# Flamingo block on one core: the first stage in a new order, with weight loads on ScalarE's queue

### What does this kernel compute?

```python
def reference(x, ctx, mask, g_xattn, g_ffn, Wq, bq, Wk, bk, Wv, bv, Wo, bo, w_gate, w_up, w_down):
    # x: (8, 512, 512), ctx: (8, 77, 512), mask: (8, 1, 512, 77), all float32 or int32
    x = x + tanh(g_xattn[0]) * attention(layernorm(x), ctx, ctx, mask)    # 16 heads of 32
    x = x + tanh(g_ffn[0]) * swiglu(layernorm(x))                          # hidden 1536
    return x

def attention(query, key, value, mask):
    q, k, v = heads(query @ Wq + bq), heads(key @ Wk + bk), heads(value @ Wv + bv)
    scores = einsum('bhqd,bhkd->bhqk', q, k) / sqrt(32)
    probs = softmax(where(mask == 0, -1e9, scores))
    return join(einsum('bhqk,bhkd->bhqd', probs, v)) @ Wo + bo

def swiglu(x):    # w_gate, w_up: (1536, 512), w_down: (512, 1536), int32 in -127..127
    wg, wu, wd = w_gate / 127, w_up / 127, w_down / 127
    return (silu(x @ wg.T) * (x @ wu.T)) @ wd.T
```

### Which lines change?

The column products for Wq's group of maxima are issued between the two key halves, and the high layernorm parts on ScalarE ahead of Wq's split. VectorE makes the low layernorm parts ahead of the query and key scales. Wg and Wu are loaded from ScalarE's queue once the biases have landed, and no longer from SyncE's queue behind the layernorm transposes. The first keys are put in their blocks by eight DMAs and no longer by ScalarE. The maxima of Wg and Wu are taken in quarters, as Wd's were. The values of batch 0 move into the slots, and the tables are set anew.

```diff
--- before.py
+++ after.py
@@ -61,7 +61,6 @@
 SLOTS = G_SLOTS + TT
 SCORE_SLOT = [-1, 2, 5, 8]
 TURN_SLOT = [4, 7, 10, 13]
-SCORE_SLOT_0 = [-1, 1, 5, 8]
 HALF = B // 2
 
 
@@ -76,13 +75,14 @@
 
 
 
-V_STEPS = {0: 1, 1: 2, 2: 3, 4: 4, 5: 5, 7: 6, 8: 7}
-LARGEST_STEPS = {3: [(WU, 0)], 4: [(WO, 0)], 8: [(WD, 0)], 9: [(WD, 1)], 10: [(WD, 2)], 11: [(WD, 3)]}
-SCALE_STEPS = {4: [WU], 5: [WO], 12: [WD]}
-SPLIT_STEPS = {1: [(WG, 2)], 2: [(WG, 3)], 4: [(WU, 0)], 5: [(WU, 1), (WU, 2)], 6: [(WU, 3)], 7: [(WO, 0)],
-               12: [(WD, 0), (WD, 1)], 13: [(WD, 2), (WD, 3)]}
-CLEAR_STEPS = {0: [(0, 0), (0, 1)], 4: [(1, 0)], 6: [(1, 1)], 9: [(2, 0)], 10: [(2, 1)]}
-LOW_STEPS = {3: [WG], 7: [WU], 8: [WO]}
+V_STEPS = {s: s for s in range(B)}
+LARGEST_STEPS = {0: [(WU, 0)], 1: [(WU, 1)], 2: [(WU, 2)], 3: [(WU, 3)], 4: [(WO, 0)],
+                 5: [(WD, 0)], 6: [(WD, 1)], 7: [(WD, 2)], 8: [(WD, 3)]}
+SCALE_STEPS = {4: [WU], 5: [WO], 9: [WD]}
+SPLIT_STEPS = {0: [(WG, 2)], 1: [(WG, 3)], 4: [(WU, 0)], 5: [(WU, 1), (WU, 2)], 6: [(WU, 3)], 7: [(WO, 0)],
+               9: [(WD, 0)], 10: [(WD, 1)], 11: [(WD, 2)], 12: [(WD, 3)]}
+CLEAR_STEPS = {0: [(0, 0)], 1: [(0, 1)], 3: [(1, 0)], 5: [(1, 1)], 8: [(2, 0)], 10: [(2, 1)]}
+LOW_STEPS = {2: [WG], 7: [WU], 8: [WO]}
 
 
 
@@ -308,7 +308,7 @@
             return big[2][:, :].rearrange("p (n s) -> p n s", s=P)
 
         def score_slot(b):
-            return SCORE_SLOT_0 if isinstance(b, int) and b == 0 else SCORE_SLOT
+            return SCORE_SLOT
 
         def stream(b):
 
@@ -411,7 +411,9 @@
                             turn_probs(0, c, 1)
                     if s - 1 in V_STEPS:
                         store_values(V_STEPS[s - 1])
-                    if s == 4:
+                    if s == 2:
+                        load_values(0)
+                    if s == 3:
                         sp.wait_ge(w_hi_done, 2)
                         sp.wait_ge(w_lo_done, 2)
                         sp.dma_start(stage_a[:, :].rearrange("p (m n) -> p m n", m=MH),
@@ -477,15 +479,16 @@
             sp.dma_start(wv_sb, wv.rearrange("(k p) n -> p k n", p=P)).then_inc(wv_loaded, 16)
             load_mask(0)
             turn_layernorm(0, 0)
-            sp.dma_start(stage_a[:, :].rearrange("p (k n) -> p k n", k=KD),
-                         wg_t.rearrange("(k p) n -> p k n", p=P)).then_inc(wg_loaded, 16)
-            sp.dma_start(stage_b[:, :].rearrange("p (k n) -> p k n", k=KD),
-                         wu_t.rearrange("(k p) n -> p k n", p=P)).then_inc(wu_loaded, 16)
+            sp.wait_ge(const_set, 3)
+            sp.wait_ge(k_lo_done, 1)
+            for a, parts in ((0, k_hi), (1, k_lo)):
+                for j in range(HPC):
+                    part = slice(HD * j, HD * (j + 1))
+                    sp.dma_start(k_blocks[part, a, :, CT * j:CT * (j + 1)], parts[part, :, 0:CT]).then_inc(k_first, 16)
+            sp.dma_start(k_all, k_parts).then_inc(k_stored, 16)
             sp.dma_start(x1[:, :, :], wo.rearrange("(k p) n -> p k n", p=P)).then_inc(wo_loaded, 16)
             load_x(1)
 
-            store_values(0)
-            load_values(0)
             first_slots()
             with sp.Fori(1, B - 1) as b:
                 slots(b)
@@ -575,7 +578,9 @@
                             low_values(V_STEPS[s])
                         for n, half in CLEAR_STEPS.get(s, []):
                             if n == 0 and half == 0:
-                                pool.wait_ge(k_first, 1)
+                                pool.wait_ge(k_lo_done, 1)
+                            if n == 1 and half == 0:
+                                pool.wait_ge(k_first, 2 * 16 * HPC)
                                 pool.wait_ge(k_stored, 16)
                             if n == 2 and half == 0:
                                 pool.wait_ge(v_done, B)
@@ -595,7 +600,6 @@
                 layernorm_scale2(b, 3)
 
             layernorm_scale1(0)
-            low_values(0)
             slots(0, False)
             with pool.Fori(1, B - 1) as b:
                 slots(b, True)
@@ -685,16 +689,6 @@
                 act.wait_ge(k_done, n + 1)
                 act.activation(k_stage[:, c, cols], k_bank[n % 4][:, 0:HALF * CT], ACT.Identity,
                                bias=bk_sb[:, c:c + 1]).then_inc(k_copied, 1)
-
-            def first_keys():
-
-                act.wait_ge(const_set, 3)
-                for a, parts in ((0, k_hi), (1, k_lo)):
-                    for j in range(HPC):
-                        part = slice(HD * j, HD * (j + 1))
-                        ins = act.activation(k_blocks[part, a, :, CT * j:CT * (j + 1)], parts[part, :, 0:CT],
-                                             ACT.Identity)
-                ins.then_inc(k_first, 1)
 
             def split_in_parts(n, quarter):
                 if n == WO:
@@ -754,18 +748,18 @@
 
             def front(b, between=None):
                 for c in range(KD):
-                    if c == 2 and between is None:
-                        act.wait_ge(k_lo_done, 1)
-                        act.dma_start(k_all, k_parts).then_inc(k_stored, 16)
-                        first_keys()
                     copy_q(b, c)
 
             act.wait_ge(bias_loaded, 32)
-            for half in (0, 1):
-                for c in range(KD):
-                    copy_keys(c, half)
+            for dst, src, loaded in ((stage_a, wg_t, wg_loaded), (stage_b, wu_t, wu_loaded)):
+                act.dma_start(dst[:, :].rearrange("p (k n) -> p k n", k=KD),
+                              src.rearrange("(k p) n -> p k n", p=P)).then_inc(loaded, 16)
+            for c in range(KD):
+                copy_keys(c, 0)
+            high_layernorm(0, 0)
             split_weights(WQ, wq_hi[:, :, :], pt_sb[:, :, :])
-            high_layernorm(0, 0)
+            for c in range(KD):
+                copy_keys(c, 1)
             act.wait_ge(k_done, 2 * KD)
             act.wait_ge(k_copied, 2 * KD)
             act.wait_ge(scale_done, SCALE_ORDER.index(KB) + 1)
@@ -773,7 +767,6 @@
             front(0)
             act.wait_ge(small_loaded, 48)
             act.activation(tgate[:, :], gates[:, :], ACT.Tanh).then_inc(tgate_done, 1)
-            high_values(0)
             split_in_parts(WG, 0)
             split_in_parts(WG, 1)
             slots(0, False)
@@ -992,21 +985,16 @@
                                          ALU.add).then_inc(out_done, 1)
 
             def largest_weight(n, quarter=0):
-                if n == WG:
-                    dve.wait_ge(wg_loaded, 16)
-                    largest(n, stage_a[:, :])
-                elif n == WU:
-                    dve.wait_ge(wu_loaded, 16)
-                    largest(n, stage_b[:, :])
-                elif n == WO:
+                if n == WO:
                     dve.wait_ge(wo_loaded, 16)
                     largest(n, x1[:, :, :].rearrange("p k n -> p (k n)"))
                 else:
-                    dve.wait_ge(wd_loaded, 16)
-                    dve.tensor_reduce(amax_q[:, quarter:quarter + 1], stage_a[:, HID * quarter:HID * (quarter + 1)],
+                    dve.wait_ge((wg_loaded, wu_loaded, wd_loaded)[n - WG], 16)
+                    src = stage_b if n == WU else stage_a
+                    dve.tensor_reduce(amax_q[:, quarter:quarter + 1], src[:, HID * quarter:HID * (quarter + 1)],
                                       AX.X, ALU.max, apply_absolute_value=True).then_inc(amax_q_done, 1)
                     if quarter == 3:
-                        dve.wait_ge(amax_q_done, 4)
+                        dve.wait_ge(amax_q_done, 4 * (n - WG + 1))
                         dve.tensor_reduce(amax[:, n:n + 1], amax_q[:, :], AX.X, ALU.max).then_inc(amax_done, 1)
 
             def low_parts(n):
@@ -1135,23 +1123,20 @@
             largest(WQ, pt_sb[:, :, :].rearrange("p k n -> p (k n)"))
             weight_scales(WQ)
             apply_layernorm1(0)
+            for t in range(TT):
+                low_layernorm(0, 0, t)
             query_key_scales()
             low_weights(WQ, wq_lo[:, :, :], pt_sb[:, :, :], wq_hi[:, :, :])
-            for t in range(TT):
-                low_layernorm(0, 0, t)
-            low_keys()
             dve.wait_ge(wv_loaded, 16)
             largest(WV, wv_sb.rearrange("p k n -> p (k n)"))
+            low_keys()
+            for c in range(KD):
+                largest_weight(WG, c)
+                low_queries(0, c)
+            mask_caps(0)
             value_scales()
-            mask_caps(0)
-            low_queries(0, 0)
-            low_queries(0, 1)
-            largest_weight(WG)
-            for c in range(2, KD):
-                low_queries(0, c)
             weight_scales(WG)
             dve.wait_ge(bv_scaled, 1)
-            copy_values(0)
             slots(0, False)
             front(1, 0)
             with dve.Fori(1, B - 1) as b:
@@ -1252,7 +1237,7 @@
                     pe.wait_ge(q_lo_done, n + 1)
                 if c == 0 and r == 0:
```

(9 more changed lines are left out.)

### What did one profiled run look like?

How to read it: one execution, slowest core, us unless ns; L and a number is a source line. 1 busy time by engine, 2 the same in 40 slices (tenths; PEclk the granted TensorE clock), 3 DMA queues, 4 the chain that set the end, 5 groups by cost and what they waited for, 6 DMA issues and landing times.

```text
span 890.4 us, 13733 instructions
## 1 busy us (share of the span) xinstructions
PE 798.6 (90%) x3860; PEld 368.1 (41%) x3860; DVE 584.8 (66%) x1168; ACT 508.4 (57%) x1545; POOL 324.7 (36%) x361
## 2 busy tenths in 40 slices
PE   6467550799999999999999999999999999997998
PEld 4222120344444444444444444444444444443443
DVE  4646667557766876777676767685777587755331
ACT  1348285379717981699149923993389428951330
POOL 1005236214532553254325542443335343542230
PEclk9778685799999999999999999999999999999999
DMA  7292646335463347434642565345534553352001
GB/s 264 58 400 72 194 92 143 84 94 89 91 168 105 71 85 177 117 59 88 168 133 47 95 150 137 67 82 133 139 83 76 129 140 92 72 114 77 1 0 48
DMA packets 236438, 98.73 MB, mean 111 GB/s; under 512 B 213384, under 2 KB 219128, under 8 KB 236280
## 3 DMA queue, kind: packets, MB, share of 16 engines
q1 hardware_dynamic: 234536, 93.96, 43.4%
q10 hardware_dynamic: 1872, 4.41, 1.6%
HBM read 36.46 MB, written 11.54 MB: 54 GB/s over the span
## 4 chain that ended last, share of the span: by engine, by line
PE 86%; DVE 6%; ACT 3%; DMA 2%; issue 1%; SPq 1%; POOL 0%; DVEq 0%; ACTq 0%
PE big L1174 58%; PE big L1347 18%; PE sc L1174 5%; PE big L1199 2%; PE aux L1280 2%; DVE amax L793 2%; ACT prob L647 1%; DMA pt<-p 1%; DMA wd_lo<-in_ctx_t 1%; DMA xt<-xn 1%; SPq L376 1%; PE aux L1174 0%; DVE stats L886 0%; DVE amax_q L1006 0%; ACT wu_hi L613 0%
## 5 line engine op out<-in xcount | busy, mean ns | idle before, releaser
L541 POOL TENSOR_TENSOR stage_a<-stage_b,stage_a 128x512 f16<-128x512 f32 x96 | 111.1, 1157 | 291.6 <-ACT stage_a L680 291.6
L1174 PE MATMUL big<-xt,wg_hi 128*128 128x512 f16 x768 | 182.6, 381 | 5.1 <-DMA xt<-xn 3.6
L1174 PE MATMUL big<-xt,wu_hi 128*128 128x512 f16 x768 | 182.1, 380 | 0.0
L647 ACT ACTIVATE prob<-prob,nmax 128x77 f32<-128x77 f32 x512 | 176.2, 350 | 9.2 <-DVE nmax L955 9.2
L1347 PE MATMUL big<-wd_hi,stage_a 128*128 128x512 f16 x768 | 169.5, 379 | 0.0
L976 DVE SCALAR_TENSOR_TENSOR stage_b<-stage_b,big 128x512 f32<-128x512 f32 x96 | 65.7, 684 | 107.4 <-ACT stage_b L673 107.4
L1174 PEld LDWEIGHTS big<-xt,wu_hi 128*128 128x128 f16 x768 | 74.2, 98 | 94.0 <-issue 7.3
L1347 PEld LDWEIGHTS big<-wd_hi,stage_a 128*128 128x128 f16 x768 | 74.1, 98 | 93.1 <-issue 5.6
L1174 PEld LDWEIGHTS big<-xt,wg_hi 128*128 128x128 f16 x768 | 75.2, 98 | 87.2 <-issue 6.8
L529 POOL TENSOR_TENSOR prob<-prob,rsums 128x308 f32<-128x308 f32 x128 | 93.8, 753 | 19.9 <-DVE rsums L960 19.9
L657 ACT ACTIVATE p<-prob 128x616 f16<-128x616 f32 x128 | 90.9, 715 | 16.8 <-POOL prob L529 13.6
(11 more groups left out here) (127 smaller groups left out, 998.6 us busy)
## 6 DMA issues: line engine op xcount, KB each, us to landing
xa<-in_x SPq DMA_DIRECT2D x9, 1024.0 KB, 5.0
out<-x SPq DMA_DIRECT2D x28, 256.0 KB, 2.1
stage_a<-in_wg_t SPq DMA_DIRECT2D x1, 3072.0 KB, 11.8
stage_b<-in_wu_t SPq DMA_DIRECT2D x1, 3072.0 KB, 22.5
stage_a<-in_wd_t SPq DMA_DIRECT2D x1, 3072.0 KB, 12.2
x<-in_x SPq DMA_DIRECT2D x12, 256.0 KB, 2.8
x<-in_x ACTq DMA_DIRECT2D x12, 256.0 KB, 2.7
wd_lo<-in_ctx_t SPq DMA_DIRECT2D x2, 616.0 KB, 7.2
```

What stands on the lines that cost most here:

```text
L541: pool.tensor_tensor(h_lo[:, m, :], hf[:, m % 2, :], h_hi[:, m, :], ALU.subtract).then_inc(h_lo_done, 1)
L647: ins = act.activation(cols, cols, ACT.Exp, bias=nmax[:, c % 2, t, j:j + 1], accum_out=psums[:, c % 2, t, j:j + 1])
L1174: mm = pe.matmul(bank, lhs, rhs, start=(n == 0), stop=(n == len(pairs) - 1))
```

### How long did it take before?

| | |
|---|---|
| time, median of 3 runs | 892.4 us (892.28 to 892.44) |
| profiled execution: time, span | 892.2 us, 890.4 us |
| busy, share of the span | PE 90%, DVE 66%, ACT 57%, POOL 36% |
| mean granted TensorE clock | 0.952 of full |
| `stage_a<-in_wg_t`, 3072 KB, issue to landing | 11.8 us |
| `stage_b<-in_wu_t`, 3072 KB, issue to landing | 22.5 us |
| `pt<-in_wq`, 1024 KB, issue to landing | 10.6 us |

### What happened to the run time?

The edit saved 1.4% of the run time.

The changed kernel takes 879.9 us (median of 4 runs, 879.15 to 881.8) against 892.42 us before; the ratio is 0.986, with a 95% interval of 0.9846 to 0.9874. The profiled execution took 880.1 us, its span is 878.3 us, and the mean granted clock is 0.961.

What follows compares the result with a forecast made beforehand. No single engine was taken to bound the first stage, but a chain of handovers. 13 us to the first mask step plus 5 us after it made 18 us off 892.4, about 875 us, range 864 to 886.

Steps and rivals of the forecast that it cites:

- the maximum of Wg: Between queries and first mask step: run in quarters between low query parts, most of its 6.55 us vanishes behind the queries.
- The terms for the queries: First stage, before the steady loop: queries start 5 to 7 us sooner and may take 2 us less.
- for the slots: After the first mask step: finer Wu quarters and earlier Wd maximum and split give perhaps 5 us more.
- Wq's landing: First stage: Wg and Wu travelling beside x, Wq and the transposes put it some 5 us later than it could be.
- The early maxima: First stage: maxima across partitions put between the key halves can start the scales up to 8.3 us sooner.
- TensorE's clock: Queries, 13.08 us at a lowered clock: with less idle time before them they may take 2 us less.
- The first mask step was forecast near 57: End of the query stage: first mask step expected near 57 instead of 69.93, 13 us sooner.
- the extra batch of values: Slot 0: values of batch 0 move in from idle TensorE time; a batch takes 5.84 us at a low clock.
- the finer tables: Slots: finer Wu quarters and earlier Wd maximum and split offset the moved values and give perhaps 5 us more.
- The danger that was named: First stage: weight traffic delays Wq and transposes, queries start no sooner, extra values lengthen slots; about 896 us, slower 0.06.

### Why was the prediction right, and where its sizes were off?

The forecast was 875 us, 18 us off, in a range of 864 to 886; the kernel took 879.9 us, 12.5 us off. The direction was right and so was the largest single term, the maximum of Wg. The terms for the queries and for the slots were too big, and one loss was missed; the measured time is in the range because the range was wide enough for that.

**The main cause is that the maximum of Wg left the path.** The prediction said that the 6.55 us reduction, on which the first mask step had waited, would vanish behind the queries once Wg is loaded early and the reduction is cut in quarters. The stretch from the end of the queries to the first mask step fell from 13.23 to 6.16 us. With the four quarters alone put back behind the queries the kernel took 888.1 us and the mask step came 7.5 us later: 7.4 us of the 12.5 by the ratios of each kernel's time to that before. The early load is needed for it. With Wg and Wu loaded only after the layernorm transposes, VectorE idled 8.4 us for Wg, and although the queries had started at 32.27 the kernel took 879.4 us.

**The queries start 4.2 us sooner, where 5 to 7 were forecast, and run 0.4 us shorter, where 2 were.** The forecast charged the shared traffic to Wq's landing, some 5 us. That was the wrong victim: the last local maximum ended at 19.07 instead of 17.59, 1.5 us later. The layernorm parts were ready early enough, and the first of the four layernorm transposes was issued at 24.66 instead of 36.33, 11.7 us sooner. But the load of Wv stood ahead of them in SyncE's queue, and the queues took turns packet by packet: from 24.66 to 32 us ScalarE's queue moved 370 packets and 2.27 MB of weights, SyncE's 371 packets and 0.76 MB of Wv, and no packet under 512 bytes, as those of the transposes are, moved at all. Wv landed 26.4 us after its issue, against 13.2 before, and the four transposes took 12.85 us to issue, against 5.43. With Wu alone held back until they had landed, the queries started at 32.82 and the kernel took 873.5 us; so this collision costs the change 6.4 us. Loading Wg and Wu only after Wv had landed did not avoid it: the transposes then ran beside the weights themselves until about 41 us, the queries started at 45.62 in the profiled execution, and the kernel took 885.2 us.

The early maxima, with which the prediction began, count for little in this kernel: with them put back behind both key halves the queries started at 40.69, still 2.9 us sooner than before the change, and the kernel took 881.3 us. By then the weight traffic was nearly over. Without the collision they may be worth more; no run tried that. That the 2.9 us come from the low layernorm parts, now made ahead of the scales, is argued from the earlier transposes (32.46 against 36.33) and was not tried alone.

TensorE's clock did not recover as hoped either: TensorE stood idle for 10.63 us before the queries instead of 12.59, the granted clock was 0.50 in the last us of both pauses, and the first products took 631 to 634 ns instead of 379 in both kernels.

From 35 to 40 us of the kernel that loads Wg and Wu after Wv, ScalarE's queue moved 319 packets and 1.96 MB, and SyncE's, with the transposes, 319 packets and 0.08 MB. The Trainium skill, "DMA: Bandwidth & Descriptors", section "Queues, rings and completion order", says that each DMA engine takes turns between the queues that have work, a packet at a time; the trace agrees.

**The first mask step was forecast near 57 and came at 58.27.** The prediction's own terms, some 6 and 2 us at the queries and most of 6.55 us behind them, were entered as 13 us. Measured were 4.2, 0.4 and 7.1 us, together 11.7. The term for the queries was too big by 3.4 us; that the sum is only 1.3 us off is partly luck, as the forecast left some of the 6.55 us out and the stretch gave all of it.

**The slots were to give 5 us and gave 1.8.** With the old slot tables beside the rest of the change the kernel took 880.7 us, no different from the changed one within the intervals. The forecast had the extra batch of values cost about as much as its 5.84 us, and the finer tables give that back and 5 us more. Both terms were too big: with the old tables but the values in slot 0 the stretch from the first mask step to the projection took 91.8 us, against 92.1 before and 90.3 in the changed kernel, so the values did not show as a cost and the tables gave 1.5 us. Two waits stand where the tables were to give more. Wd is loaded earlier, from SyncE's own queue, and two transposes of probabilities behind it take 11.49 us to issue, where 2.65 is usual. And VectorE waits 5.91 us for GpSimd to clear Wg's low part: VectorE makes that part in slot 2 instead of 3, while the second clear has moved to slot 1, behind values for which GpSimd waits on ScalarE. Neither was undone alone, so what each of them costs stays open.

**About 1 us is lost in the projection**, which the prediction did not look at. Its first products run at the lower of TensorE's two levels, a granted clock of 0.50, for 4.3 us instead of 2.6. In the trace before:

```profile
164.12 0.63 PE L1174 MATMUL big<-wo_lo,qa_hi 128*128 128x512 f16 x1
164.55 0.55 PE L1174 MATMUL big<-wo_hi,qa_hi 128*128 128x512 f16 x1
164.93 0.38 PE L1174 MATMUL big<-wo_hi,qa_lo 128*128 128x512 f16 x1
```

and after:

```profile
148.59 0.61 PE L1159 MATMUL big<-wo_hi,qa_hi 128*128 128x512 f16 x1 [1.43 <-DVE qa_lo L963]
...
152.41 0.63 PE L1159 MATMUL big<-wo_hi,qa_hi 128*128 128x512 f16 x1
152.83 0.49 PE L1159 MATMUL big<-wo_hi,qa_lo 128*128 128x512 f16 x1
153.16 0.38 PE L1159 MATMUL big<-wo_lo,qa_hi 128*128 128x512 f16 x1
```

The projection starts at 162.01 before and 148.59 after; ten products run in the slow manner instead of six, at about 0.21 us more each from one start to the next, or 0.85 us.

**The danger that was named** was that weight traffic delays the transposes so far that the queries start no sooner. That mechanism is real, for the transposes more than for Wq. It took back 6.6 of the 10.8 us by which the queries could have started sooner (32.82 against 43.62), and not all of them, because the traffic had all but ended at 35 us.

### What carries over to other kernels?

When a bulk load is moved to start early on another queue, look for what it will run beside on the path, and for what stands in that queue behind a load that it slows: here the load of Wv was slowed and a chain of transposes behind it paid, and holding back the one load that was not yet needed (Wu) gave half as much again as the whole change. A reduction that only needs data already present belongs in the waits of an in-order engine, cut to the size of those waits. And a step made ready 11.7 us earlier is worth only what its next resource can take: ask what holds that resource at the new time.

### What was not expected of the hardware?

A queue of small packets beside a queue of large ones gets its share of the packets, and hardly any of the bytes. The four layernorm transposes are 4224 packets of some 250 bytes. With almost no other traffic 3743 of them moved in 6.2 us (26.6 to 32.8 us of the kernel that holds Wu back); beside Wg and Wu it was 319 in 5 us, one for each packet of the weights, or about a ninth of the rate. The four take 5.43 us to issue with the engines nearly free, and 18.49 us in the kernel that holds Wg and Wu until Wv has landed, one of them 12.46 us. SyncE, which issues them, is held for that time as well, so all that stands behind them in its list is late too.

The second form needs no second queue. Behind a bulk load in its own queue a transpose waits for that load, as behind Wv in the changed kernel, and in the slots behind Wd (11.49 us for two).

This is not special to transposes. The eight little key transfers landed in 1.9 us each (the median) in the changed kernel, in 5.3 us beside Wu, and in 11.5 us beside Wg and Wu.
